# Six low-part subtractions of the second layer's expert weights moved from VectorE to GpSimd

**Profile.** One profiled execution on the slowest core, in us unless ns is written; L12 is line 12 of the kernel. 1 busy time (PEld: TensorE's weight loads), 2 busy tenths in 40 slices (PEclk: granted clock), 3 DMA queues, 4 the chain that ended last, 5 costly groups with the idle time before them and its releaser, 6 DMA issues.

```text
span 556.1 us, 11903 instructions
## 1 busy us (share of the span) xinstructions
PE 513.3 (92%) x4206; PEld 440.6 (79%) x4206; DVE 465.6 (84%) x988; ACT 291.8 (52%) x558; POOL 171.4 (31%) x304
## 2 busy tenths in 40 slices
PE   3779898999999999999999888898999999999987
PEld 2568787898989989989889676667798888878776
DVE  3799899998888988898899989799889898968454
ACT  4767445355455545554675636662645464544522
POOL 3766633345335343344344112121111112010010
PEclk9799999999999999999999988899999999999999
DMA  8920200000000000000134110000000000000000
GB/s 278 368 82 2 76 1 1 1 2 1 2 0 0 0 0 0 0 0 0 58 87 124 58 48 1 2 2 1 11 11 2 12 1 11 2 11 2 11 11 10
DMA packets 17069, 17.92 MB, mean 32 GB/s; under 512 B 2816, under 2 KB 14208, under 8 KB 17024
## 3 DMA queue, kind: packets, MB, share of 16 engines
q1 hardware_dynamic: 16592, 16.74, 9.6%
q10 hardware_dynamic: 432, 0.59, 0.3%
HBM read 16.27 MB, written 1.05 MB: 31 GB/s over the span
## 4 chain that ended last, share of the span: by engine, by line
PE 70%; DVE 16%; issue 6%; POOL 3%; ACT 2%; DMA 1%; SPq 0%; DVEq 0%; POOLq 0%; ACTq 0%
PE bank L1914 13%; PE bank L1920 12%; PE bank L1915 11%; PE bank L1916 11%; PE bank L2017 5%; PE bank L1995 4%; PE bank L1984 4%; PE bank L2204 3%; PE bank L2187 2%; PE bank L2052 2%; PE bank L2174 2%; DMA W1raw<-in_Wv 1%; POOL rs L468 1%; DVE Mx L1402 1%; DVE ss L1224 1%
## 5 line engine op out<-in xcount | busy, mean ns | idle before, releaser
L468 POOL TENSOR_TENSOR rs<-rs,neg_half 128x4 f32<-128x4 f32 x64 | 66.1, 1033 | 5.0
L797 ACT ACTIVATE V<-bank 128x512 f32<-128x512 f32 x64 | 38.5, 602 | 33.1 <-PE bank L2187 33.1
L435 POOL TENSOR_TENSOR var<-mv,eps 128x1 f32<-128x1 f32 x32 | 6.7, 209 | 156.5 <-DVE mv L1456 101.5
L1402 DVE TENSOR_REDUCE Mx<-bank 128x4 f32<-128x512 f32 x64 | 43.8, 688 | 9.5 <-PE bank L2174 9.4
L1914 PE MATMUL bank<-W1h,xfT 128*128 128x352 f32 (+1 forms) x128 | 47.1, 368 | 3.6 <-issue 1.2
L478 POOL TENSOR_TENSOR Pr<-Pr,rinv 128x512 f32<-128x512 f32 x32 | 34.1, 1067 | 52.1 <-DVE rinv L1271 52.0
L1914 PE MATMUL bank<-W1h,xaT 128*128 128x512 f32 (+1 forms) x80 | 33.8, 422 | 9.6 <-DVE Qs L1251 5.3
L1916 PE MATMUL bank<-W1h,xfT 128*128 128x352 f32 (+1 forms) x128 | 41.4, 323 | 0.0
L1915 PE MATMUL bank<-W1l,xfT 128*128 128x352 f32 (+1 forms) x128 | 41.4, 323 | 0.0
L466 POOL TENSOR_TENSOR rs<-ss,p_eps 128x4 f32<-128x4 f32 x64 | 15.0, 235 | 78.3 <-DVE ss L1224 66.1
L1914 PE MATMUL bank<-Woh,OTh 128*128 128x256 f32 x128 | 37.3, 291 | 0.0
(11 more groups left out here) (216 smaller groups left out, 1652.2 us busy)
## 6 DMA issues: line engine op xcount, KB each, us to landing
W1raw<-in_Wq SPq DMA_DIRECT2D x9, 256.0 KB, 5.3
Woraw<-in_Wo SPq DMA_DIRECT2D x4, 512.0 KB
W1raw<-in_e_gate SPq DMA_DIRECT2D x8, 176.0 KB, 2.7
W1raw<-in_e_up SPq DMA_DIRECT2D x8, 176.0 KB, 3.0
stage<-in_WuT SPq DMA_DIRECT2D x1, 1024.0 KB
stage<-in_WgT SPq DMA_DIRECT2D x1, 1024.0 KB
stage<-in_WdT SPq DMA_DIRECT2D x1, 1024.0 KB
out_x<-X SPq DMA_DIRECT2D x8, 128.0 KB, 1.7
```

The source lines that it names most:

```text
L468: e.tensor_tensor(rs[:, cols], rs[:, cols], neg_half[:, cols], ALU.pow).then_inc(rs_done, 1)
L797: e.activation(E2[:, j % 4, :], sa_bank[:, :], ACT.Exp, scale=float(D1) ** -0.5)\
L1402: e.tensor_reduce(Mx[:, a:a + HG * (HG - 1) + 1:HG], scored[:, :] .rearrange("p (h k) -> p h k", h=HG), AX.X, ALU.max).then_inc(smax_done, 1)
```

**Starting point.**

| what | value |
|---|---|
| median of 3 runs (lowest to highest) | 557.08 us (556.9 to 558.43) |
| the profiled execution, its own time and its span | 558.15 us, span 556.1 us |
| TensorE busy, matmul | 513.3 us (92%) |
| VectorE busy | 465.6 us (84%) |
| ScalarE busy | 291.8 us (52%) |
| GpSimd busy | 171.4 us (31%) |
| chain that ended last, by engine | TensorE 70%, VectorE 16%, issue 6%, GpSimd 3% |
| low parts of chunks 1 and 2 on VectorE | start 337.35 and 345.84 us, take 1.63 and 1.61 us |
| low parts of chunks 3 to 6 on VectorE | start 360.81, 365.18, 375.74, 382.21 us, take 1.62, 1.61, 1.75, 1.49 us |
| elements for each of 128 partitions, chunks 1 to 6 | 1424, 1408, 1408, 1408, 1536, 1280 |

**Computes.**

```python
logits = x @ gate_w.T
probs = jax.nn.softmax(logits.astype(jnp.float32), axis=-1)
top_w, sel = jax.lax.top_k(probs, TOP_K)
top_w = top_w / jnp.sum(top_w, axis=-1, keepdims=True)
w_te = jnp.zeros((t, e), logits.dtype).at[jnp.arange(t)[:, None], sel].add(top_w)
g = jnp.einsum('td,edf->tef', x, w_gate)
u = jnp.einsum('td,edf->tef', x, w_up)
h = jax.nn.silu(g) * u
out = jnp.einsum('tef,efd->td', h * w_te[:, :, None], w_down)
```

```python
x = x + jnp.tanh(g_xattn[1]) * cross_attention_1(layernorm(x), ctx, ...)
x = x + jnp.tanh(g_ffn[1]) * experts(layernorm(x), ...)
```

**Modification.**

`split_lo` for chunks 1 to 6 goes from VectorE's order to GpSimd's, with a new semaphore `split_done` that TensorE waits on. Chunk 1 stands right behind the memsets of `ready_layer1`, chunks 2 to 6 stand behind `ln_d(0)` and ahead of `weights(0)`. ScalarE gets waits in `c_save` and in `move_v(0)`. The generic functions (`last_batch`, `between_layers`, the steps with `nxt`) are written out as `crossing` and `closing`, and the order of all other operations is the same.

```diff
@@ gpsimd
+            def split_lo(b, at, n):
+
+                if is_step(b, at):
+                    e.wait_ge(stage_hi, 2 * TERN + n + 1)
+                    hi, lo, src = layer1_chunk(n)
+                    e.tensor_tensor(lo, src, hi.bitcast(F32), ALU.subtract).then_inc(split_done, 1)
...
                 ready_layer1()
+                split_lo(8, 8, 1)
                 ln_c(1)
-                normalise(i - 1, 3)
-                ln_f(i - 1)
+                normalise(7, 3)
+                ln_f(7)
                 ln_c(2)
                 ln_c(3)
...
                 ln_d(0)
...
+                split_lo(8, 8, 2)
+                split_lo(1, 1, 3)
+                split_lo(1, 1, 4)
+                split_lo(1, 1, 5)
+                split_lo(1, 1, 6)
+                weights(0)
+                ln_c(4)
+                ln_d(1)
+                add_bias(4)
@@ scalar
             def c_save(b):
 
                 e.wait_ge(qkv_done, b + 1)
+                wait_ge(e, va_done, 2 * (b - 1))
...
             def move_v(b):
                 e.wait_ge(vn_saved, b + 1)
                 wait_ge(e, av_done, SG * b)
+                if is_step(b, 0):
+                    e.wait_ge(tq_done, SLOTS)
+                    e.wait_ge(tk_done, SLOTS)
@@ vector
-                split_lo(i, B, 1)
...
-                split_lo(i, B, 2)
...
-                split_lo(i, 1, 3)
...
-                split_lo(i, 1, 4)
...
-                split_lo(i, 1, 5)
...
-                split_lo(i, 1, 6)
@@ tensor
                 if is_step(b, 0):
-                    e.wait_ge(stage_lo, 2 + c)
+                    e.wait_ge(split_done, 1 + c)
...
                 if is_step(b, 0) and c == 0:
-                    e.wait_ge(stage_lo, L1_CHUNKS)
+                    e.wait_ge(split_done, L1_CHUNKS - 1)
```

More of the change, by code:

```diff
@@ L309, in last, with batches @@
             return min(t, SLOTS - 1) if isinstance(t, int) else t
-        def batches(e, opening, step, last_batch):
+        def batches(e, opening, step):
             opening()
@@ L315, in batches, with steps @@
                 step(i)
[L316 to L322, removed]
+        def steps(step):
+            for i in range(2, B - 1):
+                step(i, i + 2 < B, i + 3 < B)
         def load_kv(e, c):
@@ L409, in _ @@
                 load1(n)
[L411 to L415, removed]
+            for b in range(B):
+                e.wait_ge(dres_done, b + 1)
+                e.dma_start(io["out"][b], X[:, b, :]).then_inc(out_done, 16)
             e.wait_ge(out_done, 16 * B)
@@ L583, in layer0_step, with crossing @@
                 normalise(i, 2)
-            def last_batch(i):
-                rms_q(i, 0)
-                rms_k(i, 0)
+            def crossing():
+                rms_q(7, 0)
+                rms_k(7, 0)
                 ln_c(0)
-                normalise(i - 1, 3)
[L590 to L594, removed]
-                ln_f(i - 1)
[L596 to L603, removed]
+                normalise(6, 3)
+                rms_q(7, 1)
+                rms_k(7, 1)
+                normalise(7, 0)
+                rms_q(7, 2)
+                rms_k(7, 2)
+                ln_f(6)
+                normalise(7, 1)
+                rms_q(7, 3)
+                rms_k(7, 3)
+                normalise(7, 2)
                 ready_layer1()
+                split_lo(8, 8, 1)
                 ln_c(1)
-                normalise(i - 1, 3)
-                ln_f(i - 1)
+                normalise(7, 3)
+                ln_f(7)
                 ln_c(2)
@@ L624, in layer1_step, with closing @@
                     add_bias(i + 3)
-            def last_step(i):
-                weights(i - 1)
-            steps(e, layer1_step, last_step)
+            def closing():
+                weights(6)
+                ln_d(7)
+                weights(7)
+            batches(e, opening, layer0_step)
+            crossing()
+            steps(layer1_step)
+            closing()
         @block.scalar
@@ L975, in layer0_step, with crossing @@
                 save_kt(i, 3)
[L977 to L1009, removed]
+            def crossing():
+                square_q(7, 0)
+                square_k(7, 0)
+                save_v(7, 0)
+                exponentials(6, 3)
+                tanh_up(5, 1)
+                save_qt(7, 0)
+                out_hi(6, 2)
+                save_kt(7, 0)
+                square_q(7, 1)
+                square_k(7, 1)
+                hidden_hi(5, 0)
+                sines(7)
+                exponentials(7, 0)
+                save_qt(7, 1)
+                save_kt(7, 1)
+                square_q(7, 2)
+                square_k(7, 2)
+                save_v(7, 1)
+                out_hi(6, 3)
+                save_v(7, 2)
+                split_hi(7, 7, 0)
+                hidden_hi(5, 1)
+                exponentials(7, 1)
+                out_hi(7, 0)
+                save_qt(7, 2)
+                square_q(7, 3)
+                save_kt(7, 2)
+                square_k(7, 3)
+                split_hi(7, 7, 1)
+                ffn_in_hi(6)
+                save_v(7, 3)
+                exponentials(7, 2)
@@ L1010, in last_batch @@
                 c_ctx(0)
-                out_hi(i, 1)
+                out_hi(7, 1)
                 c_inputs(0)
[L1013 to L1019, removed]
+                save_qt(7, 3)
+                tanh_up(6, 0)
+                save_kt(7, 3)
                 c_save(0)
-                hidden_hi(i - 2, 0)
+                hidden_hi(6, 0)
                 move_v(0)
@@ L1023, in between_layers @@
                 c_stack(0)
-                exponentials(i - 1, 3)
-                out_hi(i - 1, 2)
+                exponentials(7, 3)
+                out_hi(7, 2)
                 t1k_save(0)
-                tanh_up(i - 2, 1)
+                tanh_up(6, 1)
                 c_inputs(1)
                 c_ctx(1)
-                out_hi(i - 1, 3)
-                hidden_hi(i - 2, 1)
-                split_hi(i, B, 2)
+                out_hi(7, 3)
+                hidden_hi(6, 1)
+                split_hi(8, 8, 2)
@@ L1055, in between_layers, with layer1_step @@
                 t1k_save(2)
-                hidden_hi(i - 1, 1)
+                hidden_hi(7, 1)
                 ot2_save(0)
                 c_ctx(3)
-                split_hi(i, B, 3)
-                split_hi(i, B, 4)
-                split_hi(i, B, 5)
+                split_hi(8, 8, 3)
+                split_hi(8, 8, 4)
+                split_hi(8, 8, 5)
                 d_inputs(0)
-                split_hi(i, B, 6)
-            between_layers(B)
-            def layer1_step(i, nxt, frt, far):
+                split_hi(8, 8, 6)
+                exp_group(1, 0)
+                c_inputs(3)
+                tanh_chunk(0, 0)
+                exp_group(1, 1)
+                exp_group(1, 2)
+                route(0)
+                exp_group(1, 3)
+                c_save(3)
+                ov_save(1, 0)
+                exp_group(1, 4)
+                tanh_chunk(0, 1)
+                exp_group(1, 5)
+                c_ctx(4)
+                exp_group(1, 6)
+                c_stack(3)
+                exp_group(1, 7)
+                tanh_chunk(0, 2)
+                ht_hi2(0, 0)
+                ov_save(1, 1)
+                ht_hi2(0, 1)
+                tanh_chunk(0, 3)
+                ot2_save(1)
+                ht_hi2(0, 2)
+                t1k_save(3)
+                ht_hi2(0, 3)
+                d_inputs(1)
+                move_v(2)
+            def layer1_step(i, frt, far):
                 exp_group(i, 0)
@@ L1098, in layer1_step, with closing @@
                 d_inputs(i)
[L1099 to L1112, removed]
+                move_v(i + 1)
+            def closing():
+                exp_group(7, 0)
+                tanh_chunk(6, 0)
+                exp_group(7, 1)
+                exp_group(7, 2)
+                route(6)
+                exp_group(7, 3)
+                ov_save(7, 0)
+                exp_group(7, 4)
+                tanh_chunk(6, 1)
+                exp_group(7, 5)
+                exp_group(7, 6)
+                exp_group(7, 7)
+                tanh_chunk(6, 2)
+                ht_hi2(6, 0)
+                ov_save(7, 1)
+                ht_hi2(6, 1)
+                tanh_chunk(6, 3)
+                ot2_save(7)
+                ht_hi2(6, 2)
+                ht_hi2(6, 3)
+                d_inputs(7)
+                tanh_chunk(7, 0)
+                route(7)
+                tanh_chunk(7, 1)
+                tanh_chunk(7, 2)
+                ht_hi2(7, 0)
+                tanh_chunk(7, 3)
+                ht_hi2(7, 1)
+                ht_hi2(7, 2)
+                ht_hi2(7, 3)
+            batches(e, opening, layer0_step)
+            crossing()
+            steps(layer1_step)
+            closing()
         @block.vector
@@ L1699, in layer0_step, with crossing @@
                 save_pt(i, 2)
-            def last_batch(i):
+            def crossing():
```

(352 more changed lines are left out.)

179 lines of the change are left out of this document (45 added, 134 removed).

**Effect.** Slower: a run takes 1.2% more time than it did.

| | before | changed |
|---|---|---|
| median of 4 runs (lowest to highest) | 557.75 us (556.9 to 558.68) | 564.83 us (563.43 to 566.85) |
| ratio of the times, 95% interval | | 1.0124 (1.0097 to 1.015) |
| the profiled execution, its own time and its span | 558.15 and 556.1 us | 566.17 and 564.3 us |

The change costs 7 us.

A forecast was written before the change was run, and what follows sets the result against it. TensorE sets layer 1's pace, VectorE nearly full in its first step. A stall of 7.5 to 8 us, less about 2.5 won back, leaves 5 to 5.5; plus 0.7 for the clock: 563.0 us, between 559.3 and 567.0.

The forecast's parts named there:

- The length of the subtractions: GpSimd, first step of layer 1: subtracting the 7040 columns of chunks 2 to 6 takes 16 to 17.7 us in a row.
- The stall for w_te: First step of layer 1: w_te comes at about 376 us, not 368.08, so TensorE stands still 7.5 to 8 us.
- The start of the row of subtractions: GpSimd, behind ln_d(0): the subtractions start at 357.5 us instead of 358.5, with VectorE lighter.
- Chunk 1 in GpSimd's idle time, and ScalarE's new waits: Chunk 1 behind the memsets fits where GpSimd idles; ScalarE's new waits should be met already; no cost given.
- What is won back afterwards: Rest of the first step: 3.2 us less VectorE work lets TensorE win back about 2.5 us of idle time.
- The clock: TensorE: a pause may lower the granted clock for a while, as at 0.70 around 345 us; 0.7 us added.

**Why the prediction came out right, and where its account was short.**

The main cause of the 7 us is the five subtractions of chunks 2 to 6 on GpSimd in the first step of layer 1, 15.8 us in one row (9.46 + 6.32). With these five put back on VectorE and all else of the change kept, the kernel took 558.86 us beside 558.14 us for the kernel before (ratio 1.0008, 0.9993 to 1.0023), where the whole change took 564.83 beside 557.75 us (1.0124). They cost in two ways that stand in for one another. The routing weights w_te wait behind them, and some VectorE operations that read SBUF are held up while a subtraction runs. A third part, a lower granted clock, goes with both.

The forecast was 563.0 us, between 559.3 and 567.0; it was 564.83.

- **The length of the subtractions.** Forecast 16 to 17.7 us for 7040 columns, from 2.36 to 2.57 us for 1024. Measured 15.8 us, just under the range. Right.
- **The stall for w_te.** Forecast: w_te at about 376 us, and TensorE's second expert product waits 7.5 to 8 us for it. w_te came at 378.53 us, and the product started at 379.52 us instead of 369.28, 10.24 us later: 2.97 us were there before the first step, and 7.27 us arose in it. But only 1.59 us is a wait that the profile puts to w_te. The account was half of the story. The normalisation ahead of the experts took 3.23 us instead of 0.41 and a cast in the routing 3.30 instead of 0.17, each until a GpSimd subtraction ended, and TensorE waited 3.32 us for the first and 1.43 us for a score maximum behind the second. When GpSimd was made to wait until that normalisation was over, its time was 0.40 us, TensorE's wait for w_te grew to 8.1 us, and the kernel took 566.23 us. So the forecast stall is real, and w_te's chain is as long as it was said to be, whatever fills the time before it. That the loss has this size is luck in part. The 7.27 us are 2.8 us of the held-up normalisation, 2.1 us in which TensorE ran at a lower clock, and 2.4 us of waits behind the cast and w_te, and the forecast had only the last of these three. Without the late w_te the loss stays, as the next point shows.
- **What was missing.** The prediction never asked what VectorE does while GpSimd subtracts. Its account would have failed for another order: with w_te computed ahead of three of the subtractions, it came at 370.40 us, and the kernel still took 566.87 us, since three rotary products on VectorE grew from 1.53 to 7.75 us. With the normalisation kept clear as well, 565.42 us. The Trainium skill, "SBUF — State Buffer", section "Who interferes with whom", says that VectorE shares a pair of SBUF ports with GpSimd and that whoever issues first gets the pair for the whole instruction. It says that casts and tensor_scalar operations can enter a 2-port mode, in which they contend for it, that VectorE operations with two SBUF inputs contend with a GpSimd instruction that reads SBUF, and that those with at most one SBUF input outside the 2-port modes do not contend. The traces here agree: the held-up ones are a tensor_scalar, a cast, products of two SBUF tensors and a difference of one column (3.49 us); the score maxima, which read PSUM, took 0.69 us beside the subtractions, statistics of one SBUF tensor 0.42 us, and a tensor_scalar of one column 0.14 us. In which mode an operation ran the profile doesn't show.
- **The start of the row of subtractions.** Forecast 357.5 us, a little earlier than before with VectorE lighter; it was 361.39. Here the prediction failed. The 3.2 us taken off VectorE before 348 us brought nothing: from 326 to 355 us the delay of TensorE stayed at 2.9 to 3.0 us, and VectorE waited 2.75 us for TensorE at 351.65 us. The same TensorE product that started at 355.17 us before started at 358.14. Of these 3 us, 1.1 come from a rotary product at 308 us held up by the subtraction of chunk 1, 1.6 arose between 314 and 319 us, where the granted clock was 0.73 on the mean, and 0.2 were there at 290 us; in another execution of the same code up to there (GpSimd waiting for the normalisation later on), the clock was 1.00 from 310 to 320 us and the delay stayed at 1.1 us.
- **Chunk 1 in GpSimd's idle time, and ScalarE's new waits.** Said to fit, and to be met already. Chunk 1 held up a VectorE operation by 1.1 us, and yet, alone on GpSimd and with ScalarE's waits in place, it changed the time by nothing that can be measured (1.0008). Right in its effect. So the 3 us of the point above are not a fixed cost of the change.
- **What is won back afterwards.** Forecast 2.5 us. The delay fell from 11.7 us (a score product of TensorE at 374.57 us before, 386.24 now) to 8.7 us (a score maximum of VectorE at 390.16 us before, 398.82 now): 3.0 us. Right, and for the reason given: from 378 to 390 us TensorE won back 2.3 to 2.4 us in each of the six kernels in which the low parts of chunks 5 and 6 were made off VectorE, and nothing (0.0 us) in the one in which VectorE made them again.
- **The clock.** Taken as 0.7 us on top, and too small. The granted clock was 0.71, 0.95 and 0.83 in the three windows of 10 us from 360 to 390 us, 1.00 in all three before. It fell at 364 us, while TensorE stood still for 3.32 us for the held-up normalisation, and a matrix product of 360 columns behind it took 0.50 us instead of 0.33. From the product behind the normalisation (358.98 us before, 364.75 now) to a later one (363.76 before, 371.59 now) the delay grew from 5.8 to 7.8 us without a new wait. These 2.1 us and the 1.6 us at 314 us make at least 3.7 of the 8.2 us by which this execution is longer. The four runs of the changed kernel fall into two pairs: 563.43 and 563.48 us at a mean clock of 0.979, and 566.17 and 566.85 at 0.973 and 0.972. So where the clock falls goes with 3 us between executions of one kernel.
- **What stays open.** The share of each of the two ways can't be given, since taking one away lets the other grow. How much of the 7 us would be left at the clock of the kernel before is not shown either: all four runs of the changed kernel have a lower mean clock (0.972 to 0.979) than each of the 25 runs of the kernel before that the experiments were compared with (0.981 to 0.988), and no run here separates the clock from the pauses of TensorE. A kernel in which neither holds, with the full subtractions on GpSimd, was not tried. With memsets of 6.2 us in place of the subtractions the median was 561.32 us, with one operation still held up for 5.07 us.

**What to carry to other kernels.**

An engine that is idle two thirds of the time is not free capacity: ask what else waits in its own order behind the new work, and what the neighbour that you unload does in SBUF meanwhile. A long GpSimd operation on SBUF can hold up short VectorE operations until it ends, even one of one column (3.49 us). In these traces the VectorE operations on PSUM kept their time (0.69 us), so a stretch full of those is the better place for it; that was not tested. To move the small result that VectorE waits for ahead of the long work did not suffice: the kernel still took 566.87 us. When an edit takes a named wait away and the time stays, look for the operations of normal length before that are now stretched.

**What was not expected of the hardware.**

- A VectorE operation that starts just behind the start of a GpSimd one ended with it: 0.17 us became 3.30, and one column of a difference took 3.49 us. In the profile this is busy time of VectorE, not idle time, so neither VectorE's waits nor its busy share point at it; only the duration against that of the same operation elsewhere does.
- GpSimd memsets, which read nothing, hold up a tensor_scalar operation in SBUF as well, and four memsets back to back held it for 5.07 us, while in the row of subtractions it was let in after the first (3.23 us).
- With chunk 1 back on VectorE, one kernel ran from 558.78 to 566.58 us on one chip, the fast ones at a mean granted clock of 0.982 and 0.981, the others at 0.972. The kernel before stayed within 557.69 and 559.76 us in six of its seven runs on the same chip (the seventh took 1691.19 us) and within 556.68 and 559.4 us in 19 runs on another.
